# Cross-attention and mixture-of-experts kernel: key weights on another queue, statistics moved, last pair and last steps reordered

## The chip, the cores and the metric

One core of a Trainium2 chip runs the whole program as one launch. The metric is the device time of an execution in microseconds. Engines are named as in the profile: PE is TensorE, DVE is VectorE, ACT is ScalarE, POOL is GpSimd and SP is SyncE, whose queue starts most plain DMAs.

## The reference

Two layers on x (16 batches, 128 rows, 256 columns, fp32), with normed = rmsnorm(x) * norm_w:

```python
# layer 1, hidden = layernorm(x)
v_pool = concatenate([normed, ctx], axis=1)
q = normed @ q_w.T ;  k = v_pool @ k_w.T
logits = q @ k.T / 16, causal over the first 128 keys, all 128 context rows open
h_tilde = softmax(logits) @ v_pool
alpha = sigmoid(hidden @ gate_w.T + gate_b)
x = x + (1 - alpha) * hidden + alpha * h_tilde
# layer 2, hidden = layernorm(x) as 2048 rows of 256; 8 experts, 512 row numbers each
h = gelu(hidden[tok] @ W1 + b1) ;  out_e = h @ W2 + b2
x = x + zeros.at[tok].add(out_e * combine_weights[tok, e])
```

## The kernel before, in words

**Layer 1** goes over eight pairs of batches (`each_pair`; pair 0 and pairs 5 to 7 are written out, 1 to 4 are a loop). The product M of the two weights, `M_rows` (L1137), is made once, so that the logits are (hn M) times the normed keys; products marked as high and low parts run in three passes (`three_passes`, L1154). Each engine has its own order, written out by hand, and engines wait for each other by semaphores only.

- SP (L354 to L363) starts the loads in a fixed order: x of pair 0, q_w, k_w, x of pair 1, context 0, gate_w, more x, the expert weights. `x_in_s[g]` is the semaphore of x's group g; group 3 holds batches 6 to 9, which are pairs 3 and 4.
- DVE computes row statistics of x by `x_sums` (L750, one bn_stats per batch), `x_aggregates` and `x_variances` (L769), whose last instruction lets POOL compute the powers (`x_powers`, L440). Then come, per pair, `attention` (L891): `finish_diff`, two masks with row maximum (L901), a one-hot matrix (L883), `mix` (L857), `residual` (L864), the gate's logit (L928), statistics of x2 (`stats2`, `aggr2` with L879), `h_rows` of the next pair, 1 / sum, and `shift`.
- ACT copies what PE transposed (`hn_transposed`, `context_transposed`), makes the query's evacuation (`query`, L598), exp (L645), tanh (L663) and the normalised rows (`hn_rows`, L623, which waits for POOL's normed rows of the pair two before; `normalised_x2`, L615).
- POOL, per pair (`attention`, L490): x + h (L494), the normed rows of the next pair (L453), a low part of expert 0's weights (L487) and the power of the pair before (`rstd`, L471).

**Between the layers** expert 0's 512 rows are brought to PE in two ways. Rows of pairs 0 to 4 are in HBM already and are gathered by four indirect DMAs (`gather_first_rows`, L473, one for each tile of 128 list slots), and transposed by `early_rows` (L1256). Rows of pairs 5, 6 and 7 never make that trip: `late_rows` (L1264) multiplies them, as high and low parts (`late_hi`, `late_lo`; n = 0, 1, 2 for the three pairs), with one-hot matrices into the same two banks, `ps_xT`. Tile 0 is gathered after pair 6's work on POOL and tiles 1 to 3 behind x + h of pair 7. The last pair is finished on DVE half by half, b = 0 and 1 (L960 to L1016). `x_hi_part` (L709) then evacuates the rows (L712).

**Layer 2** has eight experts of eight steps f (`expert`, L1369). up(f) makes 128 of the 1024 hidden columns for all 512 slots (12 passes), ACT makes gelu twice (L731 in fp32 and L732 as high part), DVE subtracts for the low part (L1073), and down(f) adds to four output tiles (12 short passes). down of an expert's last two steps runs after up(0) and after up(1) of the next. `new_sums` (L1040) adds the tiles to the sums gathered from the output, and POOL scatters them (L546). `take_waits` (L274) is one semaphore increment on the engine. In the last expert up(7) and its gelu are made in two halves of the slots, and `last_downs` (L1338) runs the last three steps tile by tile.

The quoted lines are what holds POOL in pair 0: it waits for the fourth group of statistics ahead of x + h of pair 0.

```python
            normed_rows(0, 0)
            x_powers(6, 10, 4)
            hn_shifts(6, 10, 4)
```

## Time and profile before

| what | value |
|---|---|
| time, median of 3 runs | 277.70 us (277.69 to 277.87) |
| time of the profiled execution | 277.88 us |
| its span | 276.1 us |
| PE busy | 266.3 us, 96% of the span |
| DVE busy | 222.7 us, 81% |
| ACT busy | 180.1 us, 65% |
| POOL busy | 161.7 us, 59% |

The span is what the profile's clock covers, from the program's first record to its last; the time has some 1.8 us more around it. Busy is the sum of an engine's instructions, overlaps counted once. All starts below are us from the span's start.

### The profile page before, as it was taken

How to read it: one execution, taken by the hardware profiler on the slowest of the kernel's cores; microseconds unless marked ns; L12 is line 12 of the kernel's file. 1: busy time of each engine (PE TensorE's matmuls, PEld its weight loads, DVE VectorE, ACT ScalarE, POOL GpSimd, SP SyncE). 2: the span in 40 equal slices, each digit the busy share in tenths (PEclk: the TensorE clock that was granted, in tenths of full speed). 3: DMA queues.
4: the chain of work that ended last, by engine and by line, in shares of the span. 5: the costliest groups of instructions: out<-in, count | busy, mean ns of one | idle time of the engine just before them, and what ended most of it. 6: DMA issues, size and time to landing. Idle time of an engine off the chain costs nothing.

```text
span 276.1 us, 5494 instructions
## 1 busy us (share of the span) xinstructions
PE 266.3 (96%) x1698; PEld 237.0 (86%) x1698; DVE 222.7 (81%) x526; ACT 180.1 (65%) x341; POOL 161.7 (59%) x153
## 2 busy tenths in 40 slices
PE   6899999999989999999999999999999999999992
PEld 2689899999866989989899899899899899999992
DVE  1988999899986599978878797797887979777552
ACT  2688899886767765766666658567575675763540
POOL 4475766656835945647556457655645746604555
PEclk9999999999999999999999999999999999999999
DMA  6993258496564755635554544654446451100021
GB/s 199 358 275 100 87 143 226 129 260 225 160 197 131 286 153 157 198 117 170 154 200 147 142 141 140 188 174 138 153 133 199 155 156 69 57 21 33 34 78 69
DMA packets 30293, 42.45 MB, mean 154 GB/s; under 512 B 5251, under 2 KB 24015, under 8 KB 30148
## 3 DMA queue, kind: packets, MB, share of 16 engines
q1 hardware_dynamic: 25392, 30.00, 34.7%
q0 software_dynamic: 4608, 12.24, 14.9%
q8 instruction: 8, 0.13, 0.2%
q14 instruction: 9, 0.07, 0.1%
q10 hardware_dynamic: 276, 0.00, 0.1%
HBM read 33.54 MB, written 9.24 MB: 155 GB/s over the span
## 4 chain that ended last, share of the span: by engine, by line
PE 81%; DVE 8%; issue 4%; POOL 3%; ACT 2%; DMA 1%; DVEq 0%; POOLq 0%; ACTq 0%
PE bank L1155 22%; PE bank L1157 22%; PE bank L1156 22%; PE bank L1199 3%; PE bank L1244 3%; PE bank L1296 2%; PE bank L1315 1%; PE bank L1319 1%; PE bank L1316 1%; DMA x_all<-in_x_dram 1%; POOL out_dram L546 1%; DVE bn L754 1%; PE bank L1151 1%; PE bank L1228 1%; PE bank L1164 1%
## 5 line engine op out<-in xcount | busy, mean ns | idle before, releaser
L731 ACT ACTIVATE keysT<-bank,biasT 128x512 f32<-128x512 f32 x63 | 43.5, 690 | 65.4 <-PE bank L1157 55.0
L546 POOL DMA_INDIRECT out_dram<-h,sidx x32 | 38.5, 1205 | 37.5 <-DVE h L1045 30.5
L537 POOL DMA_INDIRECT x_all<-out_dram,idx_all x32 | 39.4, 1232 | 24.3 <-DMA out_dram<-h,sidx 16.8
L1155 PE MATMUL bank<-x_hi,w_hi 128*128 128x512 f32 (+1 forms) x114 | 45.2, 397 | 0.0
L1157 PE MATMUL bank<-x_hi,w_lo 128*128 128x512 f32 (+1 forms) x114 | 44.2, 388 | 0.0
L1156 PE MATMUL bank<-x_lo,w_hi 128*128 128x512 f32 (+1 forms) x114 | 44.1, 387 | 0.0
L533 POOL DMA_INDIRECT x_all<-token_rows,idx_all x28 | 29.8, 1066 | 19.2 <-DVE factor L1096 8.7
L1052 DVE SCALAR_TENSOR_TENSOR junk<-idx_rows,idx_f,normed 128x512 bf16<-128x512 bf16 (+1 forms) x32 | 38.6, 1206 | 3.0 <-POOL normed L557 3.0
L1078 DVE TENSOR_TENSOR w_lo<-w_raw,w_hi 128x512 fp32r<-128x512 f32 x56 | 38.4, 685 | 0.0
L1157 PE MATMUL bank<-w_hi,g_lo 128*128 128x256 f32 x128 | 36.2, 283 | 0.0
L1156 PE MATMUL bank<-w_lo,g_hi 128*128 128x256 f32 x128 | 36.2, 283 | 0.0
L1155 PE MATMUL bank<-w_hi,g_hi 128*128 128x256 f32 x128 | 36.1, 282 | 0.0
L1073 DVE TENSOR_TENSOR g_lo<-keysT,g_hi 128x512 fp32r<-128x512 f32 x32 | 22.1, 690 | 17.1 <-ACT g_hi L732 17.1
L737 ACT CAST w_hi<-w_raw 128x512 fp32r<-128x512 f32 x56 | 34.7, 619 | 0.0
L1157 PEld LDWEIGHTS bank<-x_hi,w_lo 128*128 128x128 f32 x114 | 21.4, 188 | 4.8
L1155 PEld LDWEIGHTS bank<-w_hi,g_hi 128*128 128x128 f32 x128 | 24.4, 190 | 1.3
L1156 PEld LDWEIGHTS bank<-w_lo,g_hi 128*128 128x128 f32 x128 | 24.4, 190 | 1.2
L1157 PEld LDWEIGHTS bank<-w_hi,g_lo 128*128 128x128 f32 x128 | 24.4, 190 | 0.0
L1155 PEld LDWEIGHTS bank<-x_hi,w_hi 128*128 128x128 f32 x114 | 21.5, 189 | 2.8 <-ACT g_hi L732 0.4
L1156 PEld LDWEIGHTS bank<-x_lo,w_hi 128*128 128x128 f32 x114 | 21.6, 189 | 2.4
L732 ACT ACTIVATE g_hi<-bank,biasT 128x512 fp32r<-128x512 f32 x32 | 21.8, 682 | 0.0
L1157 PE MATMUL bank<-w_hi,gateT_lo 128*128 128x256 f32 x64 | 18.0, 282 | 0.0
(172 smaller groups left out, 713.1 us busy)
## 6 DMA issues: line engine op xcount, KB each, us to landing
w_raw<-in_L_ffn_W_dram SPq DMA_DIRECT2D x32, 512.0 KB
idx_rows<-in_L_ffn_top_idx_dram SPq DMA_DIRECT2D x8, 256.0 KB, 4.1
out_dram<-x SPq DMA_DIRECT2D x8, 256.0 KB, 3.0
hn_cnat<-in_ctx_dram SPq DMA_DIRECT2D x7, 256.0 KB, 2.8
token_rows<-xn SPq DMA_DIRECT2D x7, 256.0 KB, 2.2
hn_cnat<-in_L_ffn_b_dram SPq DMA_DIRECT2D x1, 1024.0 KB, 6.6
x_all<-in_x_dram SPq DMA_DIRECT2D x3, 256.0 KB, 4.6
x_all<-in_x_dram SPq DMA_DIRECT2D x1, 768.0 KB, 8.3
```

What stands on the lines that cost most here:

```text
L533: g.indirect_dma_start(xg[:, s, t, :], None, rows_dram, list_of(e, t)).then_inc(xg_in[s], 16)
L537: g.indirect_dma_start(accg[:, t, :], None, flat, list_of(e, t)).then_inc(acc_in[t], 16)
L546: g.indirect_dma_start(flat, idx(sidx[:, t:t + 1].bitcast(U32), 0), newrow[:, t, :], None, bounds_check=N - 1, oob_is_err=False).then_inc( ...
L731: a.activation(g32[:, f % NG, :], ps_up[f % 2][:, :], ACT.Gelu_apprx_tanh, bias=bias)
L732: a.activation(g_hi[f % NG], ps_up[f % 2][:, :], ACT.Gelu_apprx_tanh, bias=bias).then_inc(g_rdy, 1)
L737: a.copy(w_hi[:, 1 - s, col], w_raw[:, col]).then_inc(whi_rdy, 1)
L1052: v.scalar_tensor_tensor(junk[:, :], rows_by_expert[:, ds(e, 1), :].rearrange("p a c -> p (a c)"), idx_f[:, ds(t * NE + e, 1)], seen[:, t, ...
L1073: v.tensor_tensor(g_lo[f % NG], g32[:, f % NG, :], g_hi[f % NG].bitcast(F32), ALU.subtract)\
L1078: v.tensor_tensor(w_lo[:, 1 - s, col], w_raw[:, col], w_hi[:, 1 - s, col].bitcast(F32), ALU.subtract).then_inc(wlo_rdy, 1)
L1155: t_.matmul(dst, lhs_hi, rhs_hi, start=first, stop=False)
L1156: t_.matmul(dst, lhs_hi, rhs_lo, start=False, stop=False)
L1157: return t_.matmul(dst, lhs_lo, rhs_hi, start=False, stop=last_one)
```

## The change

Four edits, in the order of the execution:

1. The load of k_w is issued on ACT's queue, ahead of three small loads, and no longer on SP's. On PE and ACT both M products go ahead of hn's transposes, and the transposes and the copy of context 0 go ahead of query 0. The warm-up has ten matmuls for nine.
2. On DVE the statistics of batches 6 to 9 leave the place ahead of the first masks: two behind mask 1, two with the aggregates and variances behind the gate's logit of pair 0. M_low(1) goes ahead of hnT_low(0).
3. Last pair: on POOL x + h of pair 7 goes ahead of all gathers, tiles 0 to 2 follow it, and tile 3 goes behind the power of pair 6. On PE the first late rows go behind the transposes of the probabilities, and the early and late rows are interleaved anew. On DVE the low part of the last pair's first half goes ahead of the second half's shift.
4. Experts: down(7) of an expert goes ahead of up(1) of the next; the last expert's last four steps run tile by tile; `take_waits` is left out between the last scatters.

```diff
@@ sync
             load_weight(0, q_w, wts_in)
-            load_weight(1, k_w, wts_in)
             load_x(1, 2, 4)
@@ gpsimd, attention
                 if is_last(p):
-                    gather_first_rows(range(1, NT))
+                    gather_first_rows(range(NT - 1))
...
                     rstd(p - 1, 1 - s)
-                if p == LAST - 1:
-                    gather_first_rows(range(1))
+                if is_last(p):
+                    gather_first_rows(range(NT - 1, NT))
@@ gpsimd, scatter_sums
                     pool.wait_ge(new_rdy, NT * e + t + 1)
-                    take_waits(pool)
+                    if not is_last(e):
+                        take_waits(pool)
@@ scalar
+            act.dma_start(wts[:, 1, :, :], k_w.rearrange("(k p) h -> p k h", p=P)).then_inc(wts_in, 16)
...
             M_high(0)
+            M_high(1)
             hn_transposed(0, 0)
-            M_high(1)
+            context_transposed(0, 0)
             act.wait_ge(hnT_lo_rdy, 1)
...
             query(0)
-            context_transposed(0, 0)
@@ vector
             M_low(0)
+            M_low(1)
+            hnT_low(0, 0)
             x_sums(3, 4, 1)
-            hnT_low(0, 0)
             x_aggregates(2, 4)
-            M_low(1)
...
             x_rms(0, 4, 2)
-            x_stats(6, 10, 3)
-            x_variances(6, 10)
             dve.wait_ge(ident_rdy, 2)
@@ vector, attention, first pair
                     v.tensor_copy(idx_f[:, :], idx_all[:, :, :].rearrange("p t e -> p (t e)")).then_inc(idx_rdy, 1)
+                    x_sums(6, 8, 3)
                     hnT_low(1, 1)
...
                 if is_first(p):
+                    x_sums(8, 10, 3)
+                    x_aggregates(6, 10)
+                    x_variances(6, 10)
                     h_rows(1, 1, False)
@@ vector, last pair
+            last_pair_low(0)
             last_pair_shift(1)
...
-            for b in range(2):
-                dve.wait_ge(late_hi_rdy, 3 + b)
-                dve.wait_ge(last_xn[b], 1)
-                v.tensor_tensor(late_lo[2][:, b, :], xn_last[:, b, :], late_hi[2][:, b, :].bitcast(F32),
-                                ALU.subtract).then_inc(late_lo_rdy, 1)
+            last_pair_low(1)
@@ tensor
-            keep_warm(9)
+            keep_warm(10)
...
             M_rows(0)
+            M_rows(1)
             hn_transposes(0, 0)
-            M_rows(1)
+            context_transposes(0, 0, 0)
...
             query(0, 0)
-            context_transposes(0, 0, 0)
@@ tensor, attention
-                    pe.wait_ge(log_rdy, 2 * NPAIR - 1)
-                    pe.wait_ge(late_hi_rdy, 1)
-                    for b in range(2):
-                        late_rows(0, b, late_hi, first=b == 0)
                 pe.wait_ge(exp_rdy, 2 * p + 2)
...
                 if is_last(p):
-                    early_rows(range(1))
+                    pe.wait_ge(log_rdy, 2 * NPAIR - 1)
+                    pe.wait_ge(late_hi_rdy, 1)
+                    for b in range(2):
+                        late_rows(0, b, late_hi, first=b == 0)
@@ tensor, behind the pairs (new order)
+            early_rows(range(1))
+            late_lo of n = 0
+            early_rows(range(1, NT - 1))
+            late_hi of n = 1
+            early_rows(range(NT - 1, NT))
+            late_hi of n = 2, b = 0
+            late_lo of n = 1
+            for each k: late_hi of n = 2, b = 1; late_lo of n = 2, b = 0 and 1
@@ tensor, last_downs
-                    for f in range(NF - 3, NF):
+                    for f in range(NF - 4, NF):
@@ tensor, expert
                     down(e - 1, 1 - s, NF - 2)
+                    down(e - 1, 1 - s, NF - 1)
                 up(e, s, 1)
-                if not is_first(e):
-                    down(e - 1, 1 - s, NF - 1)
                 up(e, s, 2)
...
-                    if not (is_last(e) and f == NF - 1):
+                    if not (is_last(e) and f >= NF - 2):
                         down(e, s, f - 2)
```

The block "behind the pairs (new order)" is in words; in the kernel before, the order there was: early rows of tiles 1 to 3; late_lo of n = 0; late_hi and late_lo of n = 1; late_hi of n = 2, b = 0 and 1; and for each k, late_lo of n = 2, b = 0 and 1.

## Rows read from the trace of the kernel before

**Rows 1.** Windows: length, busy of PE, PEld, DVE, ACT, POOL; clock; DMA share; GB/s
```profile
24.00:61.50 37.50, 37.28 (x255) 34.42 (x254) 34.87 (x106) 32.92 (x77) 25.47 (x22) 1.00 0.55 154
90.00:262.00 172.00, 172.00 (x1122) 156.95 (x1121) 141.42 (x269) 109.54 (x187) 100.27 (x87) 1.00 0.45 140
```

**Rows 2.** DMA issues of the first two loads, us from issue to landing
```profile
x_all<-in_x_dram SPq DMA_DIRECT2D x1, 256.0 KB, 3.7
setup_or_probs<-in_L_xattn_q_w_dram SPq DMA_DIRECT2D x1, 256.0 KB, 3.9
```

**Rows 3.** Timeline, 6 to 15 us: start, length, engine and line, idle before
```profile
6.12 1.13 PE L1139 MATMUL bank<-setup_or_probs 128*128 128x256 f32 x4 [0.77 <-DMA setup_or_probs<-in_L_xattn_k_w_dram]
...
9.07 0.69 DVE L815 TENSOR_TENSOR hnT_lo<-bank,hnT_hi 128x512 fp32r<-128x512 f32 x1 [0.30 <-ACT hnT_hi L596]
...
10.36 0.19 PEld L1155 LDWEIGHTS bank<-hnT_hi,M_hi 128*128 128x128 f32 x1 [0.86 <-DVE M_lo L807]
...
12.63 1.40 DVE L754 BATCH_NORM_STATS2 bn<-x_all 128x6 f32<-128x256 f32 x4
...
13.31 1.97 PE L1199 MATMUL bank<-keysT,qT 128*128 128x256 f32 x8 [0.38 <-ACT keysT L604]
...
14.70 0.42 DVE L901 CUSTOM_DVE_ANT_0 setup_or_probs<-bank,causal 128x256 f32<-128x256 f32 x1
14.87 1.64 POOL L442 TENSOR_TENSOR pow_out<-pow_in,half_neg 128x8 f32<-128x8 f32 x1 [0.38 <-DVE pow_in L773]
```

**Rows 4.** Timeline, 23 to 32 us: pair 1, engines POOL, DVE, PE
```profile
23.44 2.57 POOL L442 TENSOR_TENSOR pow_out<-pow_in,half_neg 128x12 f32<-128x12 f32 x1 [4.16 <-DVE pow_in L773]
...
26.70 1.72 DVE L864 SCALAR_TENSOR_TENSOR x<-diff,x_plus_h 128x512 f32<-128x512 f32 x1
...
30.49 1.99 PE L1199 MATMUL bank<-keysT,qT 128*128 128x256 f32 x8 [0.22 <-ACT qT L600]
```

**Rows 5.** All instructions on that tile: ns min/median/max, first and last start
```profile
L857 DVE SCALAR_TENSOR_TENSOR diff<-setup_or_probs,diff x7: 682/684/1518, 25.9 to 70.9; 128x512 f32<-128x512 f32 x7
```

**Rows 6.** Timeline, 61 to 86 us: last pair and hand-over, by engine
```profile
69.35 1.21 POOL L481 DMA_INDIRECT x_all<-token_rows,idx_all  x1 [0.20 <-issue]
70.58 1.30 POOL L494 TENSOR_TENSOR x_plus_h<-x_all,h 128x512 f32<-128x512 f32 x1
...
75.80 0.73 POOL L471 TENSOR_TENSOR rstd<-var_eps,half_neg 128x2 f32<-128x2 f32 x1
...
80.23 0.96 POOL L523 TENSOR_TENSOR rstd<-var_eps,half_neg 128x1 f32<-128x1 f32 x1 [1.62 <-DVE var_eps L985]
...
67.37 0.90 DVE L879 TENSOR_SCALAR var_eps<-mv 128x2 f32<-128x2 f32 x1
...
75.71 0.48 DVE L966 SCALAR_TENSOR_TENSOR diff<-bank,rinv,h 128x256 f32<-128x256 f32 x1
...
80.08 0.69 DVE L1006 TENSOR_TENSOR gateT_lo<-xn,gateT_hi 128x512 fp32r<-128x512 f32 x1
...
71.94 1.20 PE L1268 MATMUL bank<-w_hi,M_hi 128*128 128x512 f32 x4
...
83.45 1.07 ACT L712 CAST x_hi<-bank 128x512 fp32r<-128x512 f32 x2 [1.43 <-PE bank L1287]
```

**Rows 7.** DMA issues, 60 to 90 us: median us to landing
```profile
x_all<-token_rows,idx_all POOLq DMA_INDIRECT x8, 3.2
```

**Rows 8.** Timeline, 266 to 276.1 us: end of the last expert
```profile
267.09 0.19 PEld L1155 LDWEIGHTS bank<-w_hi,M_lo 128*128 128x128 f32 x1 [0.16 <-DVE gateT_lo L1069]
...
267.86 0.48 DVE L1045 SCALAR_TENSOR_TENSOR h<-bank,factor,x_all 128x256 f32<-128x256 f32 x1
...
269.26 1.02 POOL L546 DMA_INDIRECT out_dram<-h,sidx  x1 [2.86 <-DVE h L1045]
...
273.32 0.99 POOL L546 DMA_INDIRECT out_dram<-h,sidx  x1 [0.30 <-issue]
```

**Rows 9.** Chain that ended last, from 262 us: one matmul's share of it
```profile
261.95 0.12 PE bank L1156
```

More of the change, by code:

```diff
@@ L1007, in _, with last_pair_low @@
                 .then_inc(late_lo_rdy, 1)
+            def last_pair_low(b):
+                dve.wait_ge(late_hi_rdy, 3 + b)
+                dve.wait_ge(last_xn[b], 1)
+                v.tensor_tensor(late_lo[2][:, b, :], xn_last[:, b, :], late_hi[2][:, b, :].bitcast(F32),
+                                ALU.subtract).then_inc(late_lo_rdy, 1)
+            last_pair_low(0)
             last_pair_shift(1)
@@ L1271, in _ @@
             each_pair(pe, attention)
-            early_rows(range(1, NT))
-            for n in range(2):
-                if n:
-                    pe.wait_ge(late_hi_rdy, n + 1)
-                    for b in range(2):
-                        late_rows(n, b, late_hi)
-                pe.wait_ge(late_lo_rdy, n + 1)
-                for b in range(2):
-                    late_rows(n, b, late_lo)
-            for b in range(2):
-                pe.wait_ge(late_hi_rdy, 3 + b)
-                late_rows(2, b, late_hi)
+            early_rows(range(1))
+            pe.wait_ge(late_lo_rdy, 1)
+            for b in range(2):
+                late_rows(0, b, late_lo)
+            early_rows(range(1, NT - 1))
+            pe.wait_ge(late_hi_rdy, 2)
+            for b in range(2):
+                late_rows(1, b, late_hi)
+            early_rows(range(NT - 1, NT))
+            pe.wait_ge(late_hi_rdy, 3)
+            late_rows(2, 0, late_hi)
+            pe.wait_ge(late_lo_rdy, 2)
+            for b in range(2):
+                late_rows(1, b, late_lo)
             for k in range(KH):
+                cols = slice(k * P, (k + 1) * P)
+                pe.wait_ge(late_hi_rdy, 4)
+                t_.matmul(ps_xT[k][:, :], late_hi[2][:, 1, cols], onehot[:, 5, :], start=False, stop=False)
                 for b in range(2):
                     pe.wait_ge(late_lo_rdy, 3 + b)
-                    last = t_.matmul(ps_xT[k][:, :], late_lo[2][:, b, k * P:(k + 1) * P], onehot[:, 4 + b, :],
+                    last = t_.matmul(ps_xT[k][:, :], late_lo[2][:, b, cols], onehot[:, 4 + b, :],
                                      start=False, stop=(b == 1))
```

## The prediction

> **What bounds the kernel now.** I read the busy time by stage first. In the pairs TensorE is busy 37.28 of 37.50 us and in the experts 172.00 of 172.00, at a granted clock of 1.00 [rows 1]. Whatever the change moves inside those stretches is worth nothing by itself: time can come only from three seams, the set-up with pair 0, the hand-over from the last pair to expert 0, and the tail. So I read the timeline of each seam next, asking what ended each wait.
>
> Set-up: the first loads take 3.7 and 3.9 us to land [rows 2]. The product of the two weights starts at 6.12, the low part of hn transposed at 9.07, the query at 10.36 (released by M_lo of the second half, not by hn), the logits of pair 0 at 13.31 and the first mask at 14.70, right behind four more row statistics on VectorE [rows 3]. In pair 1 VectorE's residual takes 1.72 us and the logits of pair 2 start at 30.49 [rows 4].
>
> Hand-over: the mix of pair 6 takes 1518 ns where the median is 684 [rows 5]. It starts inside x + h of pair 7 on GpSimd (70.58, 1.30 us), which stands behind a gather of 1.21 us [rows 6]. From there VectorE has no gap up to 75.71, and the last variance's power (80.23, 0.96 us) leads to x_hi at 83.45 [rows 6].
>
> Tail: the first new row is made at 267.86, the first scatter starts at 269.26 and the fourth at 273.32 [rows 8]. Four scatters follow each other at (273.32 - 269.26) / 3 = 1.35 us.
>
> **Part 1, set-up.** The key weights go to ScalarE's queue, ahead of three tiny loads, and no longer stand between q_w and x. The loads after them on SP move up by one issue. Both M products now go ahead of hn's transposes. Two products take 2 x 0.9 us on TensorE (four matmuls in 1.13 us with their drain [rows 3]), so from 6.0 they end at 7.8; the transposes and the high part take the 1.3 us ahead of 9.07, so they start near 7.8 too, and the product costs nothing there. M_lo(1) leaves the place between hnT_low and the query, 10.36 - (9.07 + 0.69 + 0.06) = 0.54 us earlier for the query. The context's copy leaves the place between qT and logits and the four statistics leave the place before mask 0. Logits would start near 12.2 instead of 13.31, mask 0 near 13.3 instead of 14.70.
>
> That gain isn't kept. The same statistics return behind mask 1: two of them fit in VectorE's wait for hnT(1), the others with their aggregates and variances (2 x 0.35 for the sums [rows 3], about 1.4 us in all) stand ahead of h of pair 1. GpSimd's power for pairs 3 and 4 (1.64 us [rows 3]) moves from 14.87 to about 18.8, and x + h of pair 0 and the normed rows of pair 1, 1.30 us each by the like product of rows 6, are queued behind it and end near 23.3. By adding up VectorE's pieces from 9.07 I put the variances of pairs 5 to 7 at 22.7, in the middle of that product. The row of L879 shows a tiny tensor_scalar stretched to 0.90 us until a GpSimd product of this size ended [rows 6]; so they end at 23.5, and the power behind them (23.44 now [rows 4]) starts at about 23.5. What follows in pair 1, with its 1.72 us residual, keeps its distance from that power. I take +0.1 for the order, with -0.45 if nothing blocks as the other end. ScalarE's hn rows of pair 3 wait for those normed rows too; its next exps leave half a microsecond for it.
>
> Then the load of x itself. Nothing here shows two rings side by side at the start. Bounds: no delay of the first x (it lands after 3.7 us), or a landing only when twice the bytes have moved, which is q_w's landing now: issued 0.5 us later and landing after 3.9 us, so 0.7 us later [rows 2]. TensorE, VectorE and GpSimd all hang on that x. I take a part, 0.2. By the Trainium skill's page DMA: Bandwidth & Descriptors (Queues, rings and completion order), an engine takes turns packet by packet between the rows it has work for; by that alone the delay would be near the upper end and this part +0.8 instead of +0.3. Part 1: **+0.3 us** (from -0.45 to +0.8).
>
> **Part 2, the last pair.** x + h of pair 7 goes ahead of the gather: it starts 70.58 - 1.1 = 69.5 and ends at 70.8, before the mix starts at 70.9. The mix falls from 1.52 to 0.68 us: 0.83 less on an engine that has no gap behind it [rows 5, 6]. Two other things must not be late. The late rows' four matmuls (1.20 us at 71.94 [rows 6]) leave the place ahead of the transposes of the probabilities, so the values product is ready some 0.6 us earlier, just enough for L966 to start at 74.95 instead of 75.71. And the power of pair 6 stands behind three gathers instead of four: near 74.9 instead of 75.80, though it is asked for 0.8 earlier. The gap of 0.8 us is kept up to the last variance, 79.25 instead of 80.00. There GpSimd's power (0.96 us, beside L1006's 0.69) meets L1006 and now also the low part of the first half (half of L1006's elements, some 0.4 us): about 0.35 us of the gain goes here. It comes back on TensorE: eight of the twelve matmuls that ran from 80.83 to x_hi now go ahead of the wait, and four columns' worth stand behind the last low part, of which only the first two matter for k = 0. x_hi at 82.55 instead of 83.45: **-0.9 us** (-0.5 if the power is blocked for all of L1006 and the low part, -1.35 if not at all). The rule that says why, in the Trainium skill's SBUF — State Buffer (Who interferes with whom): a VectorE instruction with two SBUF inputs and a GpSimd one that reads SBUF exclude each other. The 1518 ns agree with it, and it would put this term at the small end.
>
> Gather 3 is issued after the power of pair 6, near 75.8, and lands 3.2 us later [rows 7], at 79.0; TensorE comes to it at 79.2. SP stores pairs 5 and 6 behind that landing, 1.2 us later than now; only expert 1's gather waits for them, and it has until 94 us. The removed gather at pair 6, the moved one, and the early rows of tile 0 behind the values product are covered by the same stretch.
>
> **Part 3, the experts.** down(7) ahead of up(1): the low parts it needs were made in the time of down(6) (each 0.69 us), so TensorE, full now [rows 1], stays full; new sums, scatter and gather come about 1.4 us earlier per expert, off the path. 0, bounds -0.2 and +0.2; the cover is ScalarE, whose gelu of step 1 moves against that of step 2.
>
> **Part 4, the tail.** One more step by tile: 12 matmuls at 0.12 [rows 9] are 1.44 us a tile instead of 1.08. With equal ends the first tile would be done 3 x 0.36 = 1.08 us earlier. TensorE loses some: it now reaches steps 6 and 7 of tile 0 before ScalarE and VectorE have made them. By the lengths of such instructions (0.69 us for a low part of this size, as L1006 in rows 6; 0.48 for a half, as L1045 in rows 8) I get 0.5 us of waits against the 0.16 now [rows 8], so its end comes 0.4 us later and the first new row 1.08 - 0.4 = 0.7 us earlier. From a new row's end to its scatter passes 269.26 - 268.34 = 0.92 us; the take_waits dropped there is worth under 0.1. First scatter at 268.5; the fourth waits for the last new row (272.0 + 0.85 = 272.8) instead of the scatter before it: 273.32 - 272.8 = **-0.5 us** (-0.2 to -0.8).
>
> **Sum.** 0.3 - 0.9 + 0 - 0.5 = -1.1 us. The profiled execution has a span of 276.1 and a time of 277.88, 0.18 above the median 277.70. Span 275.0, time 276.8; against the median **276.6 us**.
>
> **Rivals.**
> 1. x waits for k_w in full: part 1 is +0.8, the total -0.6, 277.1 us. For it: q_w's landing [rows 2]. Against: one ring alone may leave gaps which the other fills.
> 2. The front gives too: x isn't delayed and the variances slip in ahead of GpSimd's product. -0.45 - 0.9 - 0.5 = -1.85, 275.85 us. Against: rows 6 show how such a thing is blocked.
> 3. The last gather becomes the wait. If it lands 1 us later than 79.0 + 0.2, TensorE's order has it ahead of everything late, and the 0.9 us are lost: 277.5 us, no change. Against: the median landing of 3.2 us [rows 7].
> 4. Slower: GpSimd's queue head in pair 0. The power for pairs 3 and 4 waits for statistics 4 us later than now, with two products and the 2.57 us power [rows 4] behind it. If the x delay of 0.7 comes on top, ScalarE stands at hn of pair 3 until the exps of pair 1 are late by 0.5, and x + h of pair 1 then stands in front of both mix and residual (1.30 once more), the front loses 2.2 us: 278.5 us. It decides against the change from a loss of 2.0 us at the logits of pair 2. Against: the distances in pair 1 should stay as they are.
> 5. The tail doesn't do what it says: if the waits of TensorE are 0.5 longer, the fourth scatter starts where it does. 277.1 us.
>
> **How the numbers follow.** Forecast 0.52, rival 1 0.14, rival 2 0.12, rival 3 0.08, rival 4 0.07, rival 5 0.07. 0.2% (0.56 us) is about what a measurement of this kernel can tell from no change, so faster is below 277.14: most of the forecast (0.48), rival 2, half of 1 and of 5 give 0.71; slower over 278.26 is rival 4, 0.07; the rest is 0.22. Range: the forecast's bounds add up to -2.4 and +0.1; not all ends come together, so from 275.5 to 277.8, which leaves out rival 4 and the tips.
>
> **What would show it.** Right: weights product by 6.1, first VectorE row of x not over 0.3 later, mask 0 near 13.5, the power for pairs 5 to 7 near 23.6 and the logits of pair 2 at 30.8; the mix of pair 6 at 684 ns, x_hi 0.9 us nearer to the logits of pair 2 than now (52.96 us); the expert stretch unchanged; fourth scatter 0.5 us nearer to x_hi (189.87). Wrong: logits of pair 2 past 31.3 or before 30.2, a wait for the gather in early_rows, or TensorE gaps in the experts.

## The result and the profile after

The change made the kernel **slower**: 279.08 us (median of 20 runs, 278.72 to 279.67) against 277.90 for the kernel before (20 runs beside them, 277.62 to 279.34), a ratio of 1.003 with a 95% interval of 1.0018 to 1.0043. The forecast was 276.6, with a range up to 277.8. The profiled execution of after has a span of 277.4 and a time of 279.14 us.

Thirteen of those 20 executions of before lie at 277.6 to 278.2 us and seven at 278.9 to 279.3; experiment 6 takes that up.

The windows view, cut at the same events in both kernels: logits of pair 2, x_hi, transposed rows of expert 2, transposed rows of expert 7. Columns as in [rows 1]. Before:

```profile
30.49:83.45 52.96, 52.03 (x328) 46.54 (x329) 47.67 (x149) 42.27 (x95) 32.42 (x30) 1.00 0.62 184
83.45:116.36 32.91, 32.61 (x202) 28.50 (x201) 27.73 (x50) 22.45 (x39) 21.10 (x21) 1.00 0.56 184
116.36:233.10 116.74, 116.74 (x763) 106.59 (x762) 97.18 (x187) 75.98 (x131) 70.23 (x61) 1.00 0.50 152
```

After:

```profile
31.30:83.07 51.77, 51.34 (x327) 46.15 (x328) 46.99 (x149) 42.24 (x96) 32.40 (x30) 1.00 0.59 177
83.07:118.24 35.17, 33.93 (x204) 28.56 (x203) 27.17 (x50) 22.50 (x39) 21.43 (x21) 1.00 0.55 188
118.24:235.02 116.78, 116.78 (x762) 106.53 (x761) 96.98 (x186) 75.33 (x131) 71.72 (x61) 1.00 0.50 153
```

The change's account, after against before: logits of pair 2 at 31.29 instead of 30.49 [rows 4], **+0.80**; from there to x_hi 51.78 instead of 52.96, **-1.18**; from x_hi to the transposed rows of expert 2 35.17 instead of 32.91, **+2.26**; the next five experts +0.04; from expert 7's rows to the fourth scatter 39.56 instead of 40.22, **-0.66**. The sum is +1.26, and the span grew by 1.3. Both gains that were forecast are there, larger than forecast. They are eaten by a stage that the forecast had priced at nothing. TensorE, which was busy 32.61 of 32.91 us in it, now stands still for 1.24 us; its busy time, whose ends are modelled, grew by 1.32, so the waits are read below from the starts of its matmuls. The differences aren't independent of each other: with the old set-up that stage is 0.7 us longer still (experiment 5).

What holds it, in the chain that ended last of after (start, length, what), from the last pair on:

```profile
76.58 2.77 DMA x_all<-token_rows,idx_all
...
82.01 3.88 DMA token_rows<-qT
...
86.73 1.02 POOL x_all L532
...
92.44 1.83 POOL normed L554
...
94.98 1.75 POOL normed L557 x3
...
96.86 1.21 DVE junk L1059 x2
```

The fourth gather of expert 0 is issued at 76.58, behind the power of pair 6, and lands at 79.35. Only then may SP store pairs 5 and 6: it waits for all four gathers, which read the same array. SP's part of the timeline of after:

```profile
79.50 0.87 SPq L403 DMA_DIRECT2D token_rows<-xn  x2
...
81.47 1.00 SPq L392 DMA_DIRECT2D token_rows<-qT  x2
```

In the trace of before the first of these is at 77.94. From 78 to 80 us the DMA engines have little to do (share 0.23, before 0.58), from 80 to 86 more than before (0.68, before 0.50), and the second half of the last rows, issued at 82.01, lands at 85.89. Expert 1's first gather starts at 86.73, 3.66 us behind x_hi (before: 85.05, 1.60 behind). Behind it in GpSimd's queue stand three more gathers, the memset of the seen masks (1.83 us) and four affine selects, and VectorE's first slot total (it counts, through the masks, where a slot's row number stands in the expert's list) waits for these. VectorE works in the order of its program: behind the slot total stand the low part of step 3 of expert 0 and, 9.9 us of work without a gap later, x_lo of expert 1, the low part of its rows. TensorE needs both. The rows of that handover, VectorE and TensorE (its weight loads) of after:

```profile
96.86 1.20 DVE L1059 SCALAR_TENSOR_TENSOR junk<-idx_rows,idx_f,normed 128x512 bf16<-128x512 int32 x1 [5.25 <-POOL normed L557]
...
106.77 1.27 DVE L1028 TENSOR_TENSOR x_lo<-bank,x_hi 128x512 fp32r<-128x512 f32 x2
...
95.86 0.86 PEld L1307 LDWEIGHTS bank<-ident,x_all 128*128 128x128 f32 x8 [0.35 <-DMA x_all<-token_rows,idx_all]
...
98.73 0.19 PEld L1162 LDWEIGHTS bank<-w_hi,M_lo 128*128 128x128 f32 x1 [0.82 <-DVE gateT_lo L1080]
...
107.50 0.19 PEld L1330 LDWEIGHTS bank<-x_lo,w_hi 128*128 128x128 f32 x1 [0.96 <-DVE x_lo L1028]
```

Counted from one matmul's start to the next, over what the same pair of steps takes where nothing waits, TensorE loses 0.30 us at 95.86 (the gathered rows of expert 1), 0.56 at 98.73 (the low part of step 3) and 0.69 and 0.36 at 107.50 and 108.10 (x_lo of expert 1). None of these waits is in the stage of before. Three of the four are VectorE's; x_lo comes last and so sets the end of the stage. The first is the landing of expert 1's own gather, so that gather has no time left either.

Before, the slot total came at 94.88 and had also waited, 2.98 us, which cost TensorE nothing: x_lo followed at 104.86, the same 10 us behind it.

The last pair, where the gain is, VectorE of after, then ScalarE (before: 1.52 us for the mix and x_hi at 83.45 [rows 5, 6]):

```profile
71.69 0.75 DVE L856 SCALAR_TENSOR_TENSOR diff<-setup_or_probs,diff 128x512 f32<-128x512 f32 x1
...
75.71 0.48 DVE L969 SCALAR_TENSOR_TENSOR diff<-bank,rinv,h 128x256 f32<-128x256 f32 x1
...
83.07 1.29 ACT L713 CAST x_hi<-bank 128x512 fp32r<-128x512 f32 x2 [1.05 <-PE bank L1298]
```

And pairs 0 and 1 in the set-up of after, VectorE and GpSimd:

```profile
23.09 0.93 DVE L772 TENSOR_SCALAR neg_mean<-mv 128x6 f32<-128x6 f32 x1
...
22.72 1.27 POOL L452 TENSOR_TENSOR normed<-hn_cnat,vec_bc 128x512 f32<-128x512 f32 x1
24.25 2.56 POOL L441 TENSOR_TENSOR pow_out<-pow_in,half_neg 128x12 f32<-128x12 f32 x1 [0.25 <-DVE pow_in L774]
```

The small tensor_scalar stretched to 0.93 us by GpSimd's product is just as forecast (0.90 by [rows 6]); the power behind it starts at 24.25 instead of 23.44 [rows 4].

### The profile page after: what moved, and what is told of

The parts are those of the page before. It is cut to its first block, busy times and chain, and to the rows that moved or that the text cites. A ratio compares the mean times of both kernels' runs of the same rounds, so it can differ in the third digit from the quotient of the medians.

```text
span 277.4 us, 5491 instructions
## 1 busy us (share of the span) xinstructions
PE 268.5 (97%) x1699; PEld 237.5 (86%) x1699; DVE 222.4 (80%) x526; ACT 179.4 (65%) x341; POOL 162.1 (58%) x153
## 4 chain that ended last, share of the span: by engine, by line
PE 71%; DVE 10%; POOL 6%; issue 6%; DMA 4%; ACT 1%; SPq 1%; DVEq 0%; POOLq 0%
PE bank L1162 19%; PE bank L1164 19%; PE bank L1163 19%; PE bank L1206 4%; PE bank L1250 2%; PE bank L1307 2%; POOL x_all L532 2%; DVE junk L1059 2%; DMA setup_or_probs<-in_L_xattn_q_w_dram 2%; DMA token_rows<-qT 1%; PE bank L1330 1%; POOL out_dram L546 1%; POOL x_all L480 1%; PE bank L1327 1%; DMA x_all<-token_rows,idx_all 1%
## 5 line engine op out<-in xcount | busy, mean ns | idle before, releaser
L536 POOL DMA_INDIRECT x_all<-out_dram,idx_all x32 | 41.9, 1311 | 25.6 <-DMA out_dram<-h,sidx 18.2
L546 POOL DMA_INDIRECT out_dram<-h,sidx x32 | 36.1, 1128 | 35.4 <-DVE h L1052 27.8
L1162 PE MATMUL bank<-w_hi,M_lo 128*128 128x256 f32 x64 | 18.1, 283 | 0.5 <-DVE gateT_lo L1080 0.4
```

What stands on the lines that cost most here:

```text
L536: g.indirect_dma_start(accg[:, t, :], None, flat, list_of(e, t)).then_inc(acc_in[t], 16)
L546: g.indirect_dma_start(flat, idx(sidx[:, t:t + 1].bitcast(U32), 0), newrow[:, t, :], None, bounds_check=N - 1, oob_is_err=False).then_inc( ...
L1162: t_.matmul(dst, lhs_hi, rhs_hi, start=first, stop=False)
```

## Experiments

Each kernel was timed in five rounds beside before; times are medians. "Stage" is x_hi to the transposed rows of expert 2; the first expectations count it to a point 0.17 us further on (33.08 and 35.33, and 40.06 for the tail from there). Not all kernels were timed on the same chip, so a ratio is always to the runs of before beside that kernel. Stages are read from one trace of each.

### 1. The seen masks ahead of expert 1's gathers

```diff
+            pool.wait_ge(pv_mm, NPAIR)
+            g.memset(seen, 1.0).then_inc(consts, 1)
+            pool.wait_ge(consts, 4)
+            for t in range(NT):
+                g.affine_select(out=seen[:, t, :], in_=seen[:, t, :], compare_op=ALU.is_ge, fill=DUP, base=-t,
+                                pattern=[[1, C]], channel_multiplier=-NT).then_inc(seen_rdy, 1)
             for s in range(2):
                 pool.wait_ge(xn_out[s], 16 * (NPAIR // 2) + 16 + 16 * s)
...
             gather_rows(1, 1)
-            pool.wait_ge(pv_mm, NPAIR)
-            g.memset(seen, 1.0).then_inc(consts, 1)
...
```

> The changed kernel, but GpSimd makes the seen masks in its idle time ahead of the wait for the last rows' stores, and gathers expert 1's rows behind them. Theory (the masks were late because that wait now ends 0.85 us later, and VectorE stood at the first slot total for 5.25 us with the low parts of step 3 behind it): the first slot total starts by 95 us, the rows of expert 2 are transposed 32.7 to 33.1 us after x_hi (before 33.08, changed 35.33), the span falls by 2.1 us from 277.4 to about 275.3. Rival (TensorE's loss in expert 0 comes from somewhere else, the new order of down(7) or the late x_hi of the second half): the loss stays, span 277.4.

Measured: 278.23 us, ratio 0.9983 (0.9960 to 1.0005), span 276.4. The stage is 32.99: the loss in expert 0 is gone, and all four of TensorE's waits with it. The slot total now starts at 92.62. Expert 1's gather starts at 86.89, no earlier than in after, but x_hi came later, 53.31 us behind the logits of pair 2 instead of 51.78, so that the gather stands 2.72 us behind x_hi instead of 3.66. So this run eases the gather by 0.9 us along with the masks and doesn't part the two; experiment 5 has a pair of runs that does. The timeline of this run, GpSimd and VectorE:

```profile
80.74 1.79 POOL L550 MEMSET normed<- 128x2048 bf16 x1
...
81.01 1.67 DVE L1022 TENSOR_SCALAR qT<-x,rstd,shift 128x256 f32<-128x256 f32 x1
```

VectorE's tensor_scalar takes 0.41 us without the memset beside it and 1.67 with it: it ends when the memset does.

### 2. The memset alone, behind that tensor_scalar

```diff
+            pool.wait_ge(last_xn[1], 1)
+            g.memset(seen, 1.0).then_inc(consts, 1)
             for s in range(2):
                 pool.wait_ge(xn_out[s], 16 * (NPAIR // 2) + 16 + 16 * s)
...
             gather_rows(1, 1)
-            pool.wait_ge(pv_mm, NPAIR)
-            g.memset(seen, 1.0).then_inc(consts, 1)
```

> The kernel after, with one instruction moved: GpSimd's memset of the seen masks (1.82 us at 92.44) goes into GpSimd's wait for the last rows' stores, but only once VectorE's last tensor_scalar (xn_last of the second half, 81.41 to 81.82) is done. Theory (the stores behind the last gather's landing push the chain gather of expert 1, seen masks, first slot total, low part of step 3 past TensorE): the memset runs from about 81.9 to 83.7, the first gather of expert 1 starts as before this edit (86.7), but the affine selects start near 92.6 instead of 94.4 and the first slot total near 94.9 instead of 96.9. x_hi to the transposed rows of expert 2 falls from 35.17 to 33.0 +- 0.3 (before: 32.91), x_hi stays at its distance to the logits of pair 2 (51.8 +- 0.2). Span 275.3, time 277.0 to 277.3, ratio to before 0.995 to 0.997 on this chip. Rival (the memset alone blocks VectorE, wherever it is, as in the run with the masks first): x_lo or the last low part, tensor_tensor at 82.05 and 83.69, are stretched by up to 1.2 us, x_hi or the first gelu 0.5 to 1.2 later, and the time is 278.0 or more. Rival 2 (the TensorE stall of expert 0 has another cause): stage stays at 35.2, time 279.

Measured: 277.60 us, ratio 0.9955 (0.9925 to 0.9985): faster than both kernels. Logits to x_hi stayed at 51.78. The last low part (L1015, two SBUF inputs, 0.42 us at 81.66) ran at full speed beside the memset (81.49, 1.80 us). But the stage fell only to 34.48, not to 33.0. The gather came at 87.47 here, 4.80 us behind x_hi, and the first slot total at 95.74; TensorE waits 0.96 us for the gathered rows of expert 1 and then no more for the low part of step 3:

```profile
96.10 0.86 PEld L1307 LDWEIGHTS bank<-ident,x_all 128*128 128x128 f32 x8 [1.00 <-DMA x_all<-token_rows,idx_all]
```

So the rest of the loss hangs on when the last rows are in, which the next two runs look at.

### 3. The parts by themselves

The last pair's part alone: before, with the change's hunks for it and no others. On GpSimd:

```diff
-                    gather_first_rows(range(1, NT))
+                    gather_first_rows(range(NT - 1))
...
-                if p == LAST - 1:
-                    gather_first_rows(range(1))
+                if is_last(p):
+                    gather_first_rows(range(NT - 1, NT))
```

(with `last_pair_low` on VectorE and TensorE's new order of early and late rows)

> The kernel before, with the part on the last pair alone (x + h ahead of the gathers, the fourth gather behind the power of pair 6, TensorE's new order of early and late rows, low parts of the last pair). Set-up and tail as before. Theory (part 2 gives 1.2 before x_hi and takes 2.3 behind it): logits of pair 2 to x_hi 51.8 (before 52.96), x_hi to the transposed rows of expert 2 35.2 to 35.9 (before 32.91), the tail from there 40.2. Span 276.1 - 1.2 + 2.3 to 3.0 = 277.2 to 277.9, time 0.3 to 0.6% over before. Rival (the loss in expert 0 comes from the tail part's reordered down(7), or from the set-up being later): expert 0 stays at 32.9 to 33.2 and the time is 0.3 to 0.4% below before.

Measured: 279.79 us, ratio 1.0049 (1.0021 to 1.0078). Logits to x_hi 51.81, stage 35.74. The part brings its gain and its loss with it, and by itself it makes the kernel slower.

The tail's part alone, on before:

```diff
-                    for f in range(NF - 3, NF):
+                    for f in range(NF - 4, NF):
```

(with down(7) ahead of up(1), and without `take_waits` in the last scatter, as in the change)

> The kernel before with the expert and tail edits alone (down(7) ahead of up(1), four steps by tile, no take_waits between the last scatters). Theory (this part is worth 0.6 us and costs nothing in the experts): span 275.5, the fourth scatter 0.6 us nearer to the transposed rows of the last expert than before (40.06), expert 0 as before. Rival (the new order of down(7) is what makes TensorE stall in expert 0): rows of expert 2 transposed over 0.5 us later than 116.5.

Measured: 278.17 us, ratio 0.9987 (0.9969 to 1.0006). Expert 7's rows to the fourth scatter 39.56 against 40.22, stage 32.88. So down(7) ahead of up(1) costs nothing in the experts, and the rival falls. The 0.66 us are in the trace; the interval of the time can't show them.

### 4. The gather itself

The version with the old set-up and the memset of experiment 2 (it stands in experiment 5), with the fourth gather ahead of the power of pair 6:

```diff
-                    gather_first_rows(range(NT - 1))
+                    gather_first_rows(range(NT))
...
-                if is_last(p):
-                    gather_first_rows(range(NT - 1, NT))
```

> The version with the old set-up and the early memset, with the fourth gather of expert 0 issued with the other three, ahead of the power of pair 6. Theory (the stores of pairs 5 and 6 wait for the landing of the fourth gather; DMA stands idle there and the last rows' stores land late): the fourth gather starts about 0.9 us earlier (near 74.9 instead of 75.7), SP stores pairs 5 and 6 from about 77.6 instead of 78.51, the first gather of expert 1 starts about 0.6 to 0.9 earlier against x_hi, the first slot total comes at most 11.2 after x_hi (11.85 without this), and x_hi to the rows of expert 2 falls from 33.30 to 32.9. Cost: the power of pair 6 starts 1.3 later and x_hi may come 0 to 0.4 later. Span -0.4 to 0.0 against 274.5. Rival (it is the sum of the bytes, not the landing of the gather, that sets when the last rows' stores are in): first gather of expert 1 at an unchanged distance from x_hi, 3.84.

Measured: 276.87 us, ratio 0.9962 (0.9939 to 0.9985). SP stored pairs 5 and 6 from 77.81, and the distance from x_hi to expert 1's first gather fell from 3.84 to 2.19 us. Of these 1.65 us, 0.67 come from a later x_hi; counted from the logits of pair 2 the gather is 0.98 us earlier. So the landing sets it, not the bytes, which are the same. The price was larger than expected: the power of pair 6 waited, and x_hi came 52.49 us behind the logits of pair 2 instead of 51.82, while the stage gained only 0.08 (33.21). So the part can't have both; with the masks mended the later gather is the better choice by the traces (span 274.5 against 275.1; the intervals of the times overlap).

All traces together say where the cover ends. Distance from x_hi to the first slot total, and the stage:

| run | distance, us | stage, us |
|---|---|---|
| masks first (exp. 1) | 8.45 | 32.99 |
| gathers together | 10.99 | 33.21 |
| before, and four runs with its last pair | 11.41 to 11.43 | 32.88 to 32.95 |
| that version with nine and eleven warming matmuls (exp. 5, 6) | 11.85, 11.84 | 33.30, 33.26 |
| whole change mended (exp. 5) | 12.49 | 33.89 |
| memset between (exp. 2) | 13.07 | 34.48 |
| after, and power later (exp. 5) | 13.79 | 35.17, 35.20 |
| old set-up (exp. 5) | 14.41 | 35.85 |
| old statistics (exp. 5), last pair alone | 14.45 | 35.73, 35.74 |

Up to about 11.8 us the slot total costs 0.3 us at most; from there the stage grows nearly one for one (2.44 us of stage for the 2.60 us between the fourth and the last line), as it must where the work of VectorE from the slot total to x_lo has no gap. Before stood 0.4 us from that edge.

### 5. The set-up

Old set-up, rest as after: the diff's hunks for the key weights, the statistics, the order of the products and `keep_warm` are undone.

> The changed kernel with the set-up of before (key weights on SP, old order of M, hn and context, statistics of pairs 3 and 4 ahead of the first masks). Theory (the set-up's edits cost 0.8 us at the logits of pair 2): logits of pair 2 at 30.5, span 276.6. Rival (pairs 2 to 7 would absorb it, or the loss comes from elsewhere): logits of pair 2 near 30.5 and a span over 277.1.

Measured: 279.29 us, ratio 1.0032 (1.0008 to 1.0056). The logits of pair 2 came at 30.21, so the set-up's loss was gone, but the stage is 35.85 instead of 35.17 and the span 277.0: what the front gave, expert 0 took, and no run shows why. The span fits neither the theory (276.6) nor the rival (over 277.1). With the statistics alone put back:

```diff
             x_rms(0, 4, 2)
+            x_stats(6, 10, 3)
+            x_variances(6, 10)
...
-                    x_sums(6, 8, 3)
...
-                    x_sums(8, 10, 3)
-                    x_aggregates(6, 10)
-                    x_variances(6, 10)
```

> The kernel after, with only the four row statistics, aggregates and variances of pairs 3 and 4 (batches 6 to 9) put back ahead of the first masks. Splits the set-up's +0.7 us (x landing to logits of pair 2: before 26.07, after 26.75). Theory 1 (the statistics behind the masks cost it, through GpSimd's queue and VectorE's variances blocked behind a GpSimd product for 0.93 us): GpSimd's power for those pairs runs back at about 14.9, ScalarE's wait of 1.7 us for the normed rows goes, mask 0 moves back by the statistics, 1.2 us later (from 14.03 to about 14.9 or more), and landing to logits(2) falls to 26.1 +- 0.2; time 0.6 below after. Theory 2 (TensorE's and ScalarE's new order of the products, or the key weights' queue, cost it): landing to logits(2) stays at 26.7 or grows to 27.2 since mask 0 is late again. The rest of the kernel as in after: logits(2) to x_hi 51.8, then 35.2 to 35.8 in expert 0.

Measured: 279.35 us, ratio 1.0016 (0.9991 to 1.0041). Mask 0 went back to 15.06, and 26.52 us remained to the logits of pair 2 instead of the 26.1 of theory 1. With GpSimd's power for pairs 3 and 4 behind x + h of pair 0 and the normed rows of pair 1 instead:

```diff
             normed_rows(0, 0)
-            x_powers(6, 10, 4)
-            hn_shifts(6, 10, 4)
...
                 if is_first(p):
+                    x_powers(6, 10, 4)
+                    hn_shifts(6, 10, 4)
                     x_powers(10, NB, 5)
```

> The changed kernel, but GpSimd takes the power and the shifts of pairs 3 and 4 behind x + h of pair 0 and the normed rows of pair 1, so that neither waits for the moved statistics. Theory (the head of GpSimd's queue is what costs: the variances of pairs 5 to 7 stood 0.85 us behind the product of the normed rows): the small tensor_scalar of those variances takes under 0.2 us, ScalarE's 1.7 us wait ahead of hn of pair 3 is gone, the logits of pair 2 come 0.7 to 0.9 us earlier, near 30.5, span 276.6. Rival (the moved statistics themselves make VectorE late): logits of pair 2 stay within 0.2 us of 31.29.

Measured: 279.06 us, ratio 1.0017 (0.9999 to 1.0034). The variances took 0.16 us and ScalarE's wait was gone, but a cast of 6 elements at 15.35 took 1.11 us beside the x + h that now ran there (15.14 to 16.43). The block had moved, not gone, and the logits of pair 2 came at 31.07, near the rival and not near 30.5. The load of the key weights alone:

```diff
             load_weight(0, q_w, wts_in)
-            load_weight(1, k_w, wts_in)
...
+            act.dma_start(wts[:, 1, :, :], k_w.rearrange("(k p) h -> p k h", p=P)).then_inc(wts_in, 16)
```

> The kernel before with only the load of the key weights moved from SP's queue to ScalarE's. Seven traces so far have the first row statistic of x at 4.02, 4.13, 4.13, 4.19 and 4.42 us with that load on SP's queue and at 4.34 to 4.54 with it on ScalarE's. Theory: the load of x shares the engines with the key weights and lands 0.28 us later: first statistic at 4.4 to 4.55; q_w and the loads of batches 2 to 5 one issue earlier (0.5 us), so the weights' product isn't later and may start 0.2 earlier; from the first statistic to the logits of pair 2 26.1 as before. Time +0.1 to +0.3 us against before. Rival (x is not delayed, the spread is that of the runs): first statistic at 4.1, time as before or 0.3 less.

Measured: 278.11 us, ratio 1.0001 (0.9982 to 1.0019), first statistic at 4.39. That execution had the long matmuls of experiment 6 and needed 27.38 us to the logits of pair 2, so the theory's 26.1 stays untested. The order of the products alone, with eleven warming matmuls; on TensorE:

```diff
             M_rows(0)
-            hn_transposes(0, 0)
             M_rows(1)
+            hn_transposes(0, 0)
+            context_transposes(0, 0, 0)
```

(and the change's order of the same steps on ScalarE and VectorE)

> The kernel before with the change's new order of the set-up alone (both products of the weights ahead of the transposes of hn and of the context, on TensorE, ScalarE and VectorE), the key weights still on SP's queue, the statistics still ahead of the masks; eleven matmuls on the zeroed tile, as in the run with only those, which had 26.16 us from the first row statistic to the logits of pair 2. The kernel after has 26.41 there in the executions whose product of the weights runs at full speed (26.41, 26.41, 26.52 in three runs). Theory (the order costs it: hn's transposes wait for the second product): 26.4 to 26.5, mask 0 about 0.3 later or equal against the run with eleven alone, time +0.2 to +0.3 against it. Rival (the order gives 0.5 as predicted, and the statistics and GpSimd's queue take it back): 26.16 or less, mask 0 at 14.3 or earlier.

Measured: 278.53 us, ratio 0.9988 (0.9960 to 1.0017), and 27.18 us from the first statistic to the logits of pair 2. The low parts of M stand at 8.65 and 9.37 on VectorE, hnT's low part at 9.92 instead of 9.02 in the run with eleven alone, and VectorE idled in front of them. But this execution too began the product with matmuls of 0.80 and 0.60 us, and with eleven warming matmuls and the old load the product started at 6.34 (5.83 in after). So it doesn't price the order by itself.

Where the set-up's time goes, then, from the first statistic of x:

| run | hnT's low part | mask 0 | logits of pair 2 |
|---|---|---|---|
| old set-up, six traces | 4.65 | 10.27 to 10.28 | 26.07 to 26.08 |
| new set-up, quick product (exp. 2) | 4.64 | 9.15 | 26.41 |
| after | 4.99 | 9.49 | 26.75 |
| statistics put back | 4.90 | 10.72 | 26.52 |

With a quick product (experiment 2; experiment 1 has 26.41 too) both products ahead of hn's transposes cost nothing, and mask 0 comes 1.1 us earlier. All of that and 0.34 us more is lost between mask 0 and the logits of pair 2, where the moved statistics and the blocked variances stand (0.94 us at 22.68). In after the slow product adds 0.34, and has done so by hnT's low part. With the statistics put back 0.44 us are lost ahead of mask 0 instead, some 0.25 of them at hnT's low part, behind a first matmul of 0.61 us. So neither the order nor the statistics is the cause alone; how the 0.34 us divide isn't shown. The first statistic itself comes at 4.34 to 4.54 (mean of seven 4.43) with the key weights on ScalarE's queue and at 4.02 to 4.42 (mean of nine 4.23) with them on SP's: 0.2 us for the load of x.

The kernel of before with the change's hunks for the last pair and the tail, and the memset of experiment 2:

> The best version I can name now: the kernel before with the last pair's part and the tail's part of the change, the old set-up, and the memset of the seen masks in GpSimd's wait for the last rows' stores. Theory: set-up as before (x landing to logits of pair 2: 26.1), logits(2) to x_hi 51.8, x_hi to rows of expert 2 33.0, tail 39.56. Span 276.1 - 1.2 + 0.1 - 0.66 = 274.3 to 274.6; time 276.1 to 276.4 where before has 277.9, ratio 0.993 to 0.995. Rival (memset in that place blocks VectorE): 277.3 or more. Rival 2 (with the old set-up, expert 0 has the longer stall of 35.85 seen with it, and the memset gives back only 2.0 of it): span 275.1, time 276.9, ratio 0.997.

Measured: 277.25 us, ratio 0.9954 (0.9923 to 0.9984), span 274.5, stage 33.30. Against the old set-up above, the memset's place is the only edit. The slot total moved from 14.41 to 11.85 us behind x_hi and the stage fell from 35.85 to 33.30, while expert 1's gather came only 0.4 us nearer (from 4.25 to 3.84 us behind x_hi). So at least 2.1 of the 2.9 us that the old set-up's stage had over before's are the masks' place. The profiled execution (276.31) fits the forecast; the median lies 0.9 us above it, since the runs spread from 276.3 to 278.6. And the whole change with both mends (memset, eleven warming matmuls):

> The whole change with the two mends that the runs named: the early memset of the seen masks and one more matmul on the zeroed tile (eleven). Against the version with the old set-up and the same two mends (276.5 us, 0.9938) this prices the change's set-up by itself. Theory: first row statistic 0.28 later, 0.25 to 0.35 more to the logits of pair 2, and the last rows' stores land later (slot total 13.1 us behind x_hi instead of 11.84, so 1.2 more in expert 0) as in the run with the early memset alone: 277.4 to 278.0. Rival (the set-up is worth nothing against the old one and the 34.48 us of expert 0 in that run were chance): 276.5 to 276.9.

Measured: 277.59 us, ratio 0.9956 (0.9929 to 0.9983), against 276.50 for the old set-up with the same mends (experiment 6). They weren't timed side by side, and the intervals of the ratios overlap. The stages differ in the same direction: 26.88 us to the logits of pair 2 against 26.08, with a slow product in this execution (first matmuls of 0.63 us), and 33.89 in the stage against 33.26.

### 6. Where the spread of before comes from

In the trace of the tail's part alone, logits of pair 2 were 1.0 us late, in a set-up that this part doesn't touch. The eight matmuls of the weights' product, all instructions on that line; first before, then that run:

```profile
L1139 PE MATMUL bank<-setup_or_probs x8: 379/379/483, 6.1 to 8.9; 128*128 128x256 f32 x8
```

```profile
L1140 PE MATMUL bank<-setup_or_probs x8: 387/634/794, 5.9 to 9.9; 128*128 128x256 f32 x8
```

They take up to twice as long, at a granted clock shown as 1.00 in both, and their weight loads take 0.29 to 0.34 us instead of 0.19. Ahead of them TensorE ran nine matmuls on a zeroed tile to 5.35 us and then stood idle for 0.77 and 0.56 us. Two more of those matmuls on before:

```diff
-            keep_warm(9)
+            keep_warm(11)
```

> The kernel before with eleven instead of nine matmuls on the zeroed tile before the weights land, nothing else: they end at 6.1 us instead of 5.35, so that TensorE has no gap ahead of the product of the weights. Question: what makes the 35 runs of before fall in two clusters (277.5 to 278.5 and 278.9 to 279.8)? Theory: in some executions the product starts with matmuls of 0.75 to 0.80 us instead of 0.38 (seen in one run with the same nine), and the set-up is 0.3 to 1.1 us late. Then without the gap all matmuls of the product take 0.38 to 0.5, and the runs draw together in the lower cluster: median 277.7 to 278.0, highest under 278.6. Rival: the matmuls are slow whatever came before (the clock of the time alone), or the spread comes from another place (loads from memory): spread and median as in before.

Measured: 277.76 us, ratio 0.9988 (0.9973 to 1.0002), 277.64 to 278.32 in all 12 runs, while the 29 runs of before beside them went from 277.61 to 279.82. One matmul of 756 ns was left in the profiled one. On the version of experiment 5 with the old set-up:

> The version with the old set-up and the early memset, with eleven matmuls on the zeroed tile instead of nine. If the gap theory of the set-up holds, its runs (276.3 to 278.6 with nine) draw together: median 276.4 to 276.7, highest under 277.5, ratio to before 0.992 to 0.994. If it is wrong, median 277.2 as with nine.

Measured: **276.50 us**, ratio **0.9938** (0.9915 to 0.9962), 276.35 to 276.78 in 6 runs. That is the lowest ratio of this study, 1.3 us faster than the runs of before beside it (277.8) and some 2.5 faster than after by the ratios (1.003 - 0.9938, of 278); the intervals of the other versions with the early memset overlap with it.

The traces don't bear the gap out as the cause. In this last one the eleven matmuls were over at 5.77 and the product started at 6.21, a gap of 0.44 us, and it was quick. Of nine traces with a gap of 0.25 us or more, seven had a quick product (first matmul 0.48 to 0.61 us, the rest 0.38) and two had all eight matmuls slow. Of seven with 0.14 us or less, one was quick and six had only their first one to three matmuls slow. The gap may decide how long a slow start lasts, and hardly whether there is one; one trace of each kernel doesn't show it.

## Why the prediction was wrong

**Part 3 and the last sentences of part 2** hold the step that failed: "SP stores pairs 5 and 6 behind that landing, 1.2 us later than now; only expert 1's gather waits for them, and it has until 94 us." The delay was seen (1.56 us, of which 0.80 had come from the set-up). What was wrong is "only": behind expert 1's gathers in GpSimd's queue stood the masks, behind these VectorE's slot total, and behind that the low part of step 3 and x_lo of expert 1, for which TensorE waits. VectorE's wait of 2.98 us at 94.88 is in the trace of before, and the prediction doesn't use it. The gather had no time to spare either: TensorE waited 0.30 us for its rows in after and 0.96 in experiment 2. Part 3 was priced 0 with bounds of 0.2, for down(7) alone, and that holds (stage 32.88 in experiment 3); the experts still lost 2.30 us, which stood in no term of the sum. Experiments 1, 2 and above all 5 show the masks' place, experiment 3 that the last pair's part brings the loss, experiment 4 the landing at its head.

**Part 1**, +0.3 (-0.45 to +0.8): measured +0.80, at the upper end, and not for one reason. The first statistic came 0.12 us later in these two traces (0.2 in the means of nine and seven, as chosen). "The product costs nothing there" held where the product was quick: hn's transposes at 7.81, mask 0 at 13.63 (experiment 2). The block of the variances was right in place and size (0.93 us at 23.09); what it and the moved statistics cost was put at 0.1 and measured 0.34. The last 0.34 is the slow product of this execution, 2.61 us for 1.99, with hn's transposes at 8.28; the trace of before, whose product was quick, doesn't show such a thing. By the Trainium skill's page DMA: Bandwidth & Descriptors (Queues, rings and completion order), an engine takes turns between queues packet by packet, from which the prediction estimated a delay of x near 0.7; the traces don't bear that size out.

**Part 2**, -0.9 (-1.35 to -0.5): measured -1.18. The mix fell from 1.52 to 0.75 us. The 0.8 us were kept to the last variance: VectorE's L969 starts at 75.71 and that variance at 80.00 in both traces, with the logits of pair 2 0.8 later in after. The 0.35 us that the power was to lose there didn't come (0.95 us at 80.23, as in [rows 6], with the low part of the first half beside it at 80.69, 0.42 us), and TensorE's shorter list ahead of x_hi gave 0.38.

**Part 4**, -0.5 (-0.8 to -0.2): measured -0.66.

**The range.** The bounds of the four parts add up to -2.8 and +0.3 us (-2.6 and +0.1 without part 3), not to -2.4 and +0.1. With 278.0 us as its upper end the result would still lie outside.

**Rivals.** None of them was the case. Rival 4 named the slower side, in pair 0 and with another queue; the logits of pair 2 lost 0.8 us, not its 2.0. Rival 3 named the right gather, but as a wait of TensorE for its rows (they landed at 79.35 and TensorE had no wait there); what mattered was SP, which waits for the same landing. One of the signs given for "wrong" did work: "TensorE gaps in the experts" is what the trace shows. The logits of pair 2, at 31.29, stayed just inside their bound of 31.3.

## What to carry to other kernels

When an instruction is made late, follow the queue behind it to its end, on each engine that waits for something in it, and stop only at a path with a measured margin: here gather, store, gather, masks, slot total, low parts, then TensorE. An engine's wait that costs nothing now (2.98 us on VectorE) is a margin; read how large it is before adding to what it waits for. And a part that gains and one that loses may sit in one edit: the stages, cut at the same events in both traces, tell them apart where the total can't.

## What was not expected of the hardware

- A GpSimd memset, which reads nothing, blocked a VectorE tensor_scalar for all its length (0.41 to 1.67 us), and a product of GpSimd a cast of 6 elements (1.11 us), while a tensor_tensor with two SBUF inputs ran beside the same memset in 0.42 us. The Trainium skill's page SBUF — State Buffer (Who interferes with whom) says so: tensor_scalar and cast can take the pair of ports that VectorE shares with GpSimd, and a VectorE instruction with two SBUF inputs contends only with a GpSimd one that reads. These runs agree with it.
- The weights' product began with matmuls of up to 0.80 us instead of 0.38 in some executions of one kernel and not in others, at a granted clock shown as 1.00. Two more matmuls ahead of it took the spread from before (277.64 to 278.32 in 12 runs). In after, which had no gap ahead of the product, it still began with one of 0.80, and the order alone, with eleven, had one too and a spread of 278.0 to 279.1. With them in the mended change the runs went from 276.8 to 278.7, its product with two matmuls of 0.63. What decides stays open.
- Six traces of the old set-up, in six kernels, agreed to 0.01 us (26.07 and 26.08) over 26 us, once the landing of the first load was taken off; the two others had a slow start of the product.
